# One turn of a two-stage attention and expert kernel in a new order of steps

### What is the reference?

```python
def _L0_xcond_ref(x_q, x_kv, t_vec, ...):
    xq = _ada_ln(x_q, t_vec, Wss_q, bss_q)
    xkv = _ada_ln(x_kv, t_vec, Wss_kv, bss_kv)
    q = (xq @ Wq + bq).reshape(B, Lq, nh, dh)
    kv = (xkv @ Wkv + bkv).reshape(B, Lkv, 2, nh, dh)
    k = kv[:, :, 0]
    v = kv[:, :, 1]
    scores = jnp.einsum('bqhd,bkhd->bhqk', q, k) / jnp.sqrt(jnp.float32(dh))
    attn = jax.nn.softmax(scores, axis=-1)
    out = jnp.einsum('bhqk,bkhd->bqhd', attn, v).reshape(B, Lq, H)
    return x_q + (out @ Wp + bp)
...
def _L1_xcond_ref(mix_hidden_states, global_anchor, prototype_bank, ...):
    x = mix_hidden_states
    nx = _layer_norm(x, ln_gamma, ln_beta)
    q = nx @ Wq
    k = prototype_bank @ Wk
    v = prototype_bank @ Wv
    scores = jnp.einsum('bth,bph->btp', q, k) * H ** (-0.5)
    weights = jax.nn.softmax(scores, axis=-1)
    evidence = jnp.einsum('btp,bph->bth', weights, v)
    anchor = jnp.broadcast_to(global_anchor[:, None, :], nx.shape)
    combined = jnp.concatenate([nx, evidence, anchor], axis=-1)
    router_logits = combined @ router_W + router_b
    router_probs = jax.nn.softmax(router_logits, axis=-1)
    h = jax.nn.silu(jnp.einsum('btc,ecr->bter', combined, e_w1) + e_b1)
    expert_out = jnp.einsum('bter,erh->bteh', h, e_w2) + e_b2
    routed = jnp.sum(expert_out * router_probs[..., None], axis=-2)
    g = jax.nn.sigmoid(jax.nn.silu(combined @ gate_w1 + gate_b1) @ gate_w2 + gate_b2)
    refined_delta = g * (routed @ out_w + out_b)
    return x + refined_delta
```

### Which lines change?

`turn_order` is written anew, and steps are cut finer so that they can be placed alone. The five rearrangements:

- x and the keys of the next pair become two chains: aggregation and power step are done for the four tiles of x first, then for the two of the keys; the transposes of x wait for x alone and come one unit before those of the keys; normalisation and modulation are spread over units 3 to 7 in steps of two or three ScalarE instructions, between the tanh and the copy of a unit (the normalisation stood behind the copy before).
- `load` of x moves from the start of the turn to its end, behind the gate of the third token tile, and loads two pairs ahead.
- The router's softmax (`route`) stays in two parts: the first read of the logits in unit 7, the rest (`("route", 1)`) in unit 9. `keep` moves from unit 10 to unit 12.
- The key scores are placed by hand, one to two at a time; the value products are two steps, numerators (`pvn`) and sums (`pvd`), mostly with a score in between.
- Near the turn's end, the transposed context (`ctr`, `ct_hi`) is taken ahead of the second softmax, and its remainder (`ct_lo`) between the maximum and the exponentials.

The arithmetic is the same. The core of the diff:

```diff

```

More of the change, by code:

```diff
@@ L232, in program @@
         ROW_SLOTS = 8
-        FIRST = [("power", 0), ("norm", 0), ("norm", 1), "split_ab", "trc", "tr1", "mod_c", "mod_c_lo", ("mod_x", 0), ("mod_x", 1), "x_hi", "x_lo",
-                 "kv", "kv_hi", "kv_lo", ("q", 0), ("q", 1), ("q_ev", 0), ("q_ev", 1), "q_hi", "q_lo", "stk", "stq", "split_n", "res", "ctr", "ct_hi", "ct_lo",
-                 "g", "g_hi", "g_lo"]
+        FIRST = [("power", 0), ("power", 1), *[("norm", t) for t in range(TT + 2)], "split_ab", "tr1", "trc", ("mod_c", 0), ("mod_c", 1), "c_hi", "mod_c_lo",
+                 ("mod_x", 0), ("mod_x", 1), "x_hi", "x_lo", "kv", "kv_hi", "kv_lo", ("q", 0), ("q", 1), ("q_ev", 0), ("q_ev", 1),
+                 "q_hi", "q_lo", "stk", "stq", "split_n", "res", "ctr", "ct_hi", "ct_lo", "g", "g_hi", "g_lo", ("load", 0, 1)]
         def turn_order(back, ahead):
@@ L242, in add, with hidden_unit, score @@
                     order.extend((s, 0, at) if isinstance(s, str) else (*s, at) for s in steps)
[L245 to L248, removed]
+            def hidden_unit(*steps):
+                add(*steps, at=-1)
+            def score(*units):
+                for u in units:
+                    add(("st", u), ("ex", u))
@@ L249, in turn_order @@
+            vector = {0: [("stats", 0)], 1: [("stats", 1), ("aggr", 0), ("power", 0)], 2: [("stats", 2), ("aggr", 1), ("power", 1)]}
+            scalar = {3: [("norm", 0), ("norm", 1)], 4: [("norm", 2), ("norm", 3)], 5: [("norm", 4), ("norm", 5)],
+                      6: [("mod_x", 0), ("mod_c", 0)], 7: [("mod_c", 1), "c_hi", ("mod_x", 1)]}
+            tensor = {4: ["tr1"], 5: ["trc"]}
+            hidden_unit(("hid", 0))
             for m in range(ROW_SLOTS):
                 units = range(m * MXU // ROW_SLOTS, (m + 1) * MXU // ROW_SLOTS)
-                add(("hid", m + 1), ("th", m), ("si", m), at=-1)
@@ L252, in turn_order @@
-                add(*between.get(m, ()), at=1)
+                hidden_unit(("hid", m + 1), ("th", m))
+                add(*scalar.get(m, ()), at=1)
+                hidden_unit(("si", m))
+                add(*vector.get(m, ()), at=1)
                 if m == 7:
-                    add("route", at=-1)
+                    add(("route", 0), at=-1)
                 add(*[("mxs", u) for u in units], *[("mxr", u) for u in units])
-                add(("hh", m), ("hl", m), at=-1)
-                add(*behind.get(m, ()), at=1)
@@ L259, in turn_order @@
[L259 to L263, removed]
+                hidden_unit(("hh", m), ("hl", m))
+                add(*tensor.get(m, ()), at=1)
+            add("x_hi", "x_lo", "mod_c_lo", at=1)
+            hidden_unit(("hid", 9), ("th", 8), ("si", 8))
             add("mt", "mt_hi")
@@ L265, in turn_order @@
             add("kv", "kv_hi", "kv_lo", at=1)
-            add(("hh", ROW_SLOTS), ("hl", ROW_SLOTS), at=-1)
+            hidden_unit(("hh", 8), ("hl", 8))
             add(("q", 0), at=1)
[L268 to L290, removed]
@@ new lines, in turn_order @@
+            score(0, 1)
+            hidden_unit(("th", 9))
+            add(("q", 1), ("q_ev", 0), at=1)
+            hidden_unit(("si", 9))
+            add(("q_ev", 1), at=1)
+            score(2, 3)
+            hidden_unit(("hh", 9), ("hl", 9), ("route", 1), ("hid", 10))
+            score(4, 5)
+            hidden_unit(("th", 10))
+            add("q_hi", "q_lo", at=1)
+            add(("pvn", 0))
+            hidden_unit(("si", 10))
+            score(6)
+            add(("pvd", 0))
+            hidden_unit(("hh", 10), ("hl", 10), ("hid", 11))
@@ new lines, in turn_order @@
+            add(("nrm", 0))
+            score(7, 8)
+            hidden_unit(("th", 11), ("si", 11), ("hid", 12))
+            score(9)
+            add(("pvn", 1))
+            hidden_unit(("hh", 11), ("hl", 11))
+            score(10)
+            add(("pvd", 1))
+            hidden_unit(("th", 12))
+            score(11)
+            hidden_unit(("si", 12), ("hid", 13))
+            add(("nrm", 1))
+            hidden_unit(("hh", 12), ("hl", 12), "keep")
+            score(12)
+            add(("pvn", 2))
@@ L292, in turn_order @@
+            score(13)
+            hidden_unit(("th", 13))
+            score(14)
+            add(("pvd", 2))
+            hidden_unit(("si", 13))
+            score(15)
+            hidden_unit(("hh", 13), ("hl", 13))
             vw = [[("vw", u), ("vw_hi", u), ("vw_lo", u)] for u in range(VWU)]
@@ L303, in turn_order @@
             add(("base", 1), ("gate", 1), ("out", 1), at=-1)
-            add("max2", "exp2")
+            add("ctr", "ct_hi", at=1)
+            add("max2")
+            add("ct_lo", at=1)
+            add("exp2")
             add("res", at=1)
-            add("ctr", "ct_hi", "ct_lo", at=1)
             add("w2")
@@ L310, in turn_order @@
             add("wtr")
-            add(("gate", 2), ("out", 2), ("l2", 3), at=-1)
+            add(("gate", 2), at=-1)
+            add("load", at=2)
+            add(("out", 2), ("l2", 3), at=-1)
             add("wt_hi", "wt_lo")
@@ L323, in last_order @@
                 if m == 4:
-                    order += [("route", 0, -1), ("keep", 0, -1)]
+                    order += [("route", 0, -1), ("route", 1, -1), ("keep", 0, -1)]
             for t in range(TT):
@@ L340, in run @@
             for step, u, ahead in order:
-                if step in parts:
+                if step in parts and j + ahead <= PAIRS - (step == "load"):
                     parts[step](j + ahead, u)
         def all_turns(eng, parts):
-            run(parts, [(s, 0, 0) if isinstance(s, str) else (*s, 0) for s in FIRST], 0)
+            run(parts, [(s, 0, 0) if isinstance(s, str) else (*s, 0)[:3] for s in FIRST], 0)
             run(parts, turn_order(False, True), 0)
@@ L472, in power1 @@
             def power1(j, u):
[L473 to L483, removed]
+                tiles = slice(0, TT) if u == 0 else slice(TT, TT + 2)
+                due(pool, d_mv, j, TT + 2, tiles.stop)
+                due(pool, g_rs, j - 1, 2, u + 1)
+                nc.gpsimd.tensor_tensor(vtmp[:, tiles], mv[:, tiles, 1], epsilon[:, tiles], ALU.add).then_inc(g_ve, 1)
+                due(pool, g_nm, j - 1, 2, u + 1)
+                nc.gpsimd.tensor_tensor(negmean[:, tiles], mv[:, tiles, 0], negone[:, tiles], ALU.mult).then_inc(g_neg, 1)
+                due(pool, g_ve, j, 2, u + 1)
+                due(pool, a_xn, j - 1, TT + 2, tiles.stop)
+                nc.gpsimd.tensor_tensor(rstd[:, tiles], vtmp[:, tiles], neghalf[:, tiles], ALU.pow).then_inc(g_rs, 1)
+                due(pool, g_rs, j, 2, u + 1)
+                due(pool, g_neg, j, 2, u + 1)
+                nc.gpsimd.tensor_tensor(shift[:, tiles], negmean[:, tiles], rstd[:, tiles], ALU.mult).then_inc(g_nm, 1)
             def residual(j, u):
@@ L585, in normalise @@
             def normalise(j, u):
[L586 removed]
+                due(act, g_nm, j, 2, 1 if u < TT else 2)
                 due(act, pe_trc, j - 1, 1, 1)
@@ L589, in normalise @@
                 due(act, pe_tr2, j - 2, KD, KD)
-                for t in range(TT - 1) if u == 0 else [TT - 1]:
-                    act.activation(xn[:, t, :], xin[:, t, :], ACT.Identity, scale=rstd[:, t:t + 1], bias=shift[:, t:t + 1])\
+                if u < TT:
+                    act.activation(xn[:, u, :], xin[:, u, :], ACT.Identity, scale=rstd[:, u:u + 1], bias=shift[:, u:u + 1])\
                        .then_inc(a_xn, 1)
-                for b in range(2) if u == 1 else []:
-                    act.activation(cn[0:NK, b, :], cin[0:NK, b, :], ACT.Identity, scale=rstd[0:NK, TT + b:TT + b + 1],
-                                   bias=shift[0:NK, TT + b:TT + b + 1]).then_inc(a_xn, 1)
+                else:
+                    act.activation(cn[0:NK, u - TT, :], cin[0:NK, u - TT, :], ACT.Identity, scale=rstd[0:NK, u:u + 1],
+                                   bias=shift[0:NK, u:u + 1]).then_inc(a_xn, 1)
             def modulate_x(j, k):
@@ L608, in x_hi, with modulate_c, c_hi @@
                 act.activation(feat[:, 0, :, :], x32[:, :, :], ACT.Copy).then_inc(a_xqh, 1)
-            def modulate_c(j, u):
+            def modulate_c(j, k):
                 due(act, pe_trc, j, 1, 1)
+                due(act, d_par, j, 1, 1)
                 due(act, d_kl, j - 1, 1, 1)
[L613 to L618, removed]
+                for b in range(2):
+                    lo = b * NK
+                    act.activation(kv32[:, k, lo:lo + NK], O[:, k * K2 + lo:k * K2 + lo + NK], ACT.Identity,
+                                   scale=parc[:, b, 2 * KD + k:2 * KD + k + 1],
+                                   bias=parc[:, b, 3 * KD + k:3 * KD + k + 1]).then_inc(a_kv, 1)
+            def c_hi(j, u):
                 due(act, a_kv, j, 2 * KD, 2 * KD)
@@ L708, in router_exp @@
             def router_exp(j, u):
+                if u == 0:
+                    return
                 due(act, d_lg, j, 3, 3)
@@ L731, in gate @@
```

(45 more changed lines are left out.)

16 lines of the change are left out of this document (8 added, 8 removed).

### Where does the old version spend its time?

How to read it: one execution, slowest core, us unless ns; L and a number is a source line. 1 busy time by engine, 2 the same in 40 slices (tenths; PEclk the granted TensorE clock), 3 DMA queues, 4 the chain that set the end, 5 groups by cost and what they waited for, 6 DMA issues and landing times.

```text
span 1613.4 us, 30483 instructions
## 1 busy us (share of the span) xinstructions
PE 1449.4 (90%) x11642; PEld 1006.2 (62%) x11642; DVE 1052.0 (65%) x2147; ACT 812.6 (50%) x1656; POOL 442.3 (27%) x426
## 2 busy tenths in 40 slices
PE   5848799999999999899999999998999999999997
PEld 3525557575666657576666757576675757566565
DVE  4445557576675857677676757676675757667464
ACT  1325463746455473745556373645547374554442
POOL 1010232324132332423132231414233242313132
PEclk9858899999999999999999999999999999999998
DMA  8120102011110102011110201111010201110000
GB/s 254 56 48 11 42 9 59 4 30 36 30 34 12 55 7 53 12 31 37 23 40 10 57 4 31 36 30 33 14 53 8 59 4 30 36 25 19 5 15 14
DMA packets 70066, 55.16 MB, mean 34 GB/s; under 512 B 27456, under 2 KB 66688, under 8 KB 69920
## 3 DMA queue, kind: packets, MB, share of 16 engines
q1 hardware_dynamic: 52640, 38.81, 9.4%
q10 hardware_dynamic: 17280, 14.40, 3.2%
HBM read 23.84 MB, written 8.62 MB: 20 GB/s over the span
## 4 chain that ended last, share of the span: by engine, by line
issue 31%; PE 30%; DVE 17%; ACT 11%; POOL 5%; DMA 4%; SPq 0%; ACTq 0%; POOLq 0%; DVEq 0%
PE H L1033 8%; PE S L1033 5%; DVE h L999 4%; DVE mx L893 4%; DMA xin<-in_x 4%; PE M L1033 3%; PE O L1033 3%; PE S L1185 3%; DVE acc L1015 2%; POOL hs L514 2%; ACT xn L591 2%; PE O L1202 2%; PE DN L1202 2%; POOL x1k L519 2%; PE DN L1033 2%
## 5 line engine op out<-in xcount | busy, mean ns | idle before, releaser
L514 POOL TENSOR_TENSOR hs<-h,hs 128x512 f16<-128x512 f32 x224 | 258.4, 1156 | 475.5 <-ACT hs L722 475.5
L1033 PE MATMUL H<-nx,w_n 128*128 128x512 f16 x1344 | 328.4, 380 | 31.2 <-DVE h L999 31.0
L999 DVE SCALAR_TENSOR_TENSOR h<-h,H 128x512 f32<-128x512 f32 x224 | 153.1, 683 | 208.7 <-ACT h L716 208.5
L1033 PEld LDWEIGHTS H<-nx,w_n 128*128 128x128 f16 x1344 | 124.2, 98 | 156.6 <-DVE h L999 46.0
L722 ACT ACTIVATE hs<-h 128x512 f16<-128x512 f32 x224 | 140.8, 629 | 133.1 <-DVE h L999 133.1
L1033 PE MATMUL H<-wt,vw 121*128 121x256 f16 x1344 | 183.8, 272 | 0.0
L662 ACT ACTIVATE probs<-S 120x512 f32<-120x512 f32 x256 | 145.7, 598 | 58.6 <-PE S L1185 58.4
L1033 PEld LDWEIGHTS H<-wt,vw 121*128 121x128 f16 x1344 | 130.8, 97 | 64.1
L716 ACT ACTIVATE h<-H 128x512 f32<-128x512 f32 x224 | 131.1, 585 | 69.4 <-PE H L1033 69.4
L1033 PE MATMUL S<-w_ev,ct 128*120 128x512 f16 (+1 forms) x768 | 160.6, 355 | 1.8
L893 DVE TENSOR_REDUCE mx<-S 128x4 f32<-128x480 f32 x256 | 154.8, 646 | 11.2 <-PE S L1163 10.8
(11 more groups left out here) (256 smaller groups left out, 2163.3 us busy)
## 6 DMA issues: line engine op xcount, KB each, us to landing
qst<-feat SPq DMA_DIRECT2D x192, 64.0 KB, 2.0
xin<-in_x ACTq DMA_DIRECT2D x16, 512.0 KB, 4.3
out<-x1k SPq DMA_DIRECT2D x16, 512.0 KB, 2.9
kst<-kvx SPq DMA_DIRECT2D x384, 15.0 KB, 1.8
cin<-in_ctx ACTq DMA_DIRECT2D x16, 240.0 KB, 4.8
probs<-in_L_xcond_e_w SPq DMA_DIRECT2D x6, 512.0 KB, 8.8
hs<-in_L_xcond_e_w SPq DMA_DIRECT2D x4, 512.0 KB, 10.5
qst<-mth SPq DMA_DIRECT2D x16, 128.0 KB, 3.0
```

The source lines that it names most:

```text
L514: nc.gpsimd.tensor_tensor(hs[:, 1, m, :], h32[:, m % 2, :], hs[:, 0, m, :], ALU.subtract).then_inc(g_hl, 1)
L999: nc.vector.scalar_tensor_tensor(h32[:, m % 2, :], h32[:, m % 2, :], 1.0, HB[m % 2][:, :], ALU.add, ALU.mult)\
L1033: mm = nc.tensor.matmul(bank, lhsT, rhs, start=first and n == 0, stop=last and n == len(pairs) - 1)
```

### What were the times without the change?

| | |
|---|---|
| time, median of 3 runs | 1615.83 us (1614.49 to 1618.68) |
| the profiled execution: its time, its span | 1615.25 us, 1613.4 us |
| busy: TensorE matmul, VectorE, ScalarE, GpSimd | 1449.4 us (90%), 1052.0 us (65%), 812.6 us (50%), 442.3 us (27%) |
| granted TensorE clock, mean | 0.973 |
| from GpSimd's power step of one turn to that of the next (800.88 to 892.64 us) | 91.76 us |

### Did it help?

The edit saved 4.8% of the run time.

The changed kernel takes 1536.87 us (median of four, 1535.81 to 1541.07) against 1615.34 us (median of four as well): a ratio of 0.9522 with a 95% interval of 0.951 to 0.9533, 78.5 us less. The fence of the diff ahead of the prediction is empty; this is its core. (The sentence on the router above it is also inexact: before, both parts stood in unit 7, and only the second one moves.)

A forecast was written before the change was run, and what follows sets the result against it. The prediction took TensorE to bound the turns; shorter waits for ct (15 us), maxima (5), h (10) and exponentials (6) summed to 36 us, less some 9 us for new waits: 27 us less, 1589 us, range 1562 to 1616 us.

The forecast's parts named there:

- TensorE bounds the turns, and no order can win more than about 85 us: Whole turns: TensorE busy 90.29 of 96.0 us, so any order wins at most some 85 us over 15 turns.
- The context remainder gives 15 us: Near the turn's end: with ct ahead of the exponentials, TensorE's wait of about 1.1 us a turn goes, 15 us.
- Only a third of TensorE's 31.0 us of waits for h goes, 10 us: Feed-forward units: ScalarE's norm steps before the copy, no longer before the next tanh, shorten waits for h by 10 us.
- A quarter of the 24.2 us for the exponentials goes, 6 us: Key scores: a product or unit between most pairs of scores takes 6 us off TensorE's waits for exponentials.
- Five us from VectorE's maxima: VectorE's maxima: without the load and router chain ahead of them, 5 us of TensorE's 7.6 us of waits goes.
- Nine us are lost again in new waits elsewhere: Whole kernel: some 9 us discounted from the 36 us sum for new waits that a shifted order makes elsewhere.
- The way to the slow side, copies too late for GpSimd and for the tanh two units on, 1635 us: Units: steps between tanh and copy delay copy, remainder and buffer, 1.5 us a turn, 1635 us; slower had chance 0.15.

### Why was the prediction wrong?

The direction was right, the time was not. I forecast 1589 us with a range of 1562 to 1616 us, 27 us less than before; the kernel took 1536.9 us, 78.5 us less.

**The main cause.** In the first eight feed-forward units of a turn, TensorE had idled 2.78 us of 28.10 us because of VectorE and ScalarE; now it idles 0.22 us of 24.68. The 3.4 us by which this stage is shorter are 51 us in 15 turns. With this part of the change, the earlier load and the later second half of the router alone the kernel took 1566.0 us, 50.1 us less than before. Three things in it are seen to matter:

- ScalarE's steps for the next pair run between tanh and copy of a unit, while VectorE writes h (that write frees TensorE's bank, and the copy reads it). Before, they stood behind the copy, and the two long waits for h of a turn, 0.80 and 1.02 us, came right behind them; by the starts of TensorE's units they cost 2.1 us a turn, an estimate of 32 us. With these steps behind the copy again the changed kernel took 1568.0 us, 31.2 us more. With the transposes also in unit 5, as before, it took 1582.0 us, 45.2 us more. In both runs most of the added wait (30.1 and 27.3 us) was at transposes that read a normalisation of their own unit. So they show what the whole arrangement is worth, and not the loop alone.
- The operands of the normalisation come early enough, as the tiles of x are aggregated and raised to the power a unit earlier and by themselves. With only the place of the steps changed in the kernel before, it took 1610.9 us, 5.0 us less than before: the normalisation waited 2.27 us for GpSimd's shift, in front of the copy. And the wait for the last maxima, behind VectorE's router chain, rose from 5.8 to 13.4 us.
- The load of x no longer holds VectorE in the turn's first unit. With the load alone put back to the start of the turn, the changed kernel took 1552.8 us, 15.9 us more. The normalisation did not wait for the shift there; VectorE itself was late, with its writes of h and its maxima.

The other 29 us came from the order of the key scores and value products and from the context remainder ahead of the exponentials: with both put back the kernel took 1566.0 us, and both old waits, 24.1 and 24.4 us, were back. The runs don't tell these two apart by time. By the lengths of one turn's stages they are 0.79 us and 1.00 us a turn, 12 and 15 us.

How much the later second half of the router and the earlier statistics of x each give by themselves was not tried; they are part of the 50 us.

ScalarE was busy for only 50% of the span before, and yet set TensorE's pace in these units. The Trainium skill, Perfetto Trace Analysis, Optimizing Scalar/DVE Operations, says that where ScalarE or VectorE aren't saturated but leave gaps on other engines, cutting their instructions up can let work finish sooner. The traces agree as far as they go; no run shows the finer cut apart from the new places.

**Step by step.**

- *TensorE bounds the turns, and no order can win more than about 85 us.* Right: the idle time of a turn fell from 5.72 to 0.85 us, and the change took 78.5 of the 85 us. As a bound it is not exact, since an interrupted stream also shows more busy time: in the first units 0.86 us of it went together with 2.56 us of idle time.
- *The context remainder gives 15 us.* Right: the wait fell by 15.0 us, from 24.6 to 9.6.
- *Only a third of TensorE's 31.0 us of waits for h goes, 10 us.* This is the largest mis-sized term: 27.5 us went. I had named a reason, that the normalisation stops delaying the next tanh, and then took a share of the wait that no row gave. The copies of two units with normalisation were 3.34 us apart before and 2.18 us after, and TensorE's unit (12 matmuls and its row maxima) needs 2.4 us. The loop had been longer than the unit and is now shorter, and there the wait went nearly whole. I had also overlooked the modulation of the keys, which stood behind a copy too and held TensorE longer (1.02 us) than the normalisation (0.80 us). Some 5.5 us of the 27.5 belong to the load: with it put back the waits for h were 9.0 us.
- *A quarter of the 24.2 us for the exponentials goes, 6 us.* Mis-sized as well: 22.8 us went. Before, the same pattern stood twice in a turn, two scores in a row and then the next one 0.74 us late. The new list puts a unit or a value product into each of these places, and the exponential of about 0.6 us fits under it. Reading the new list against those two places would have given nearly the whole. In time it is less: the stage of the scores is 0.79 us a turn shorter, 12 us, as the split value products take part of it back.
- *Five us from VectorE's maxima.* Nearly right for the wait I used: 4.4 us of 7.6. A second wait for the maxima, before their transposes, fell by 5.0 us more (5.8 to 0.8), and I had left it out.
- *Nine us are lost again in new waits elsewhere.* Wrong: the turn in the trace has two waits left, 0.4 us and 0.2 us. The discount rested on no row. A cost of about its size exists, but not as a wait: with the sums right behind their numerators TensorE was busy for 13.7 us less and waited 16 us more for exponentials. TensorE's busy time did not grow (1449.4 and 1445.0 us), because it shrank where waits went, by 0.86 us a turn in the first units.
- *The way to the slow side, copies too late for GpSimd and for the tanh two units on, 1635 us.* By its own terms, 1.5 us in each of 15 turns, this is 1638 us. The mechanism occurs, at small size: in the changed kernel ScalarE's tanh waits for GpSimd's remainder 14 times, 7.3 us in all, and TensorE's waits for h are 3.5 us. With the place moved alone it did harm through ScalarE instead, by the late shift.

In time and by stages, the first units were forecast to give 15 us (10 for h, 5 for the maxima) and gave 51; the scores 6 and gave 12; the context remainder 15 and gave 15; the discount of 9 us had nothing to stand for. That is the 78 us. The five falls of waits sum to nearly the same, 27.5 + 15.0 + 22.8 + 4.4 + 5.0 = 74.7 us, but partly by luck: they leave out the busy time that went with the waits in the first units (some 13 us in 15 turns), and the cost of the split value products (10 to 14 us), which nearly cancel. What failed was the share taken of the waits for h above all, then that for the exponentials and the discount, and not the reading of the bottleneck.

Where my experiments' expectations failed too: I had expected the waits for h to return when the normalisation goes behind the copy. They stayed at 3.5 us, and at 7.8 us with the transposes in unit 5, and 30.1 us and 27.3 us showed at the transposes, the first TensorE instruction that reads the late step. And I had expected little of the load's 1 us a turn to reach the end; 15.9 of 17.3 us did, because VectorE had no gap behind it.

### What carries over to other kernels?

When an engine loop such as tanh, write, copy is longer than the unit of the bottleneck engine, look for a gap inside the loop (here the 0.75 us in which ScalarE waited for VectorE) and put foreign steps there, not behind it; here, together with the earlier load, the wait went nearly whole (31.0 to 3.5 us) once the loop was shorter than the unit. Check first that the operands of what is moved are there by then: moved alone it gave 5 us, and taken back out of the finished kernel it cost 31 us. Check also which instruction reads the moved step, as the wait can show there. And where a bottleneck waits for several things with known sizes, size each by whether its cause ends before or after the bottleneck gets there, not by a round share.

### What did the hardware show that I had not expected?

VectorE's subtraction for the key features takes twice as long in the changed kernel, median 1381 ns in place of 651 ns. First the kernel before, then the changed one (durations min/median/max in ns):

```profile
L851 DVE TENSOR_TENSOR kvx<-kv,kvx x16: 649/651/657, 78.9 to 1398.7; 128x480 f16<-128x480 f32 x16
```

```profile
L889 DVE TENSOR_TENSOR kvx<-kv,kvx x16: 648/1381/1383, 79.1 to 1328.7; 128x480 f16<-128x480 f32 x16
```

In the changed kernel it falls on two GpSimd instructions. VectorE and GpSimd in one turn:

```profile
809.16 1.38 DVE L889 TENSOR_TENSOR kvx<-kv,kvx 128x480 f16<-128x480 f32 x1
```

```profile
808.88 1.16 POOL L541 TENSOR_TENSOR hs<-h,hs 128x512 f16<-128x512 f32 x1 [2.25 <-ACT hs L754]
809.99 2.55 POOL L525 TENSOR_TENSOR feat<-x,feat 128x1024 f16<-128x1024 f32 x1
```

GpSimd's first instruction ends at 810.04 and VectorE's at 810.54; GpSimd's next takes 2.55 us, against a median of 2.13 us before. With the normalisation behind the copy the same subtraction ran while GpSimd was idle, and took 0.66 us. The Trainium skill, SBUF — State Buffer, SBUF: two separate sides, says that a VectorE instruction with two SBUF inputs and a GpSimd instruction that reads SBUF lock each other out for a whole instruction. The trace agrees: 0.73 us more on one side, then 0.42 us on the other. It costs TensorE a little: from the transposes of the maxima to the next product, which reads this result, it is 0.62 us in the changed kernel (809.99 to 810.61) and 0.44 us with the normalisation behind the copy (826.83 to 827.27).

A change between fp32 and fp16 matmuls costs TensorE time. Sixteen fp32 matmuls of the numerators hold it for 1.00 us to the next start when fp16 scores follow (819.11 to 820.11), and 0.88 us when the fp32 sums follow (861.62 to 862.50 in the kernel before). A pair of fp16 scores takes 0.36 us ahead of fp32 work (820.11 to 820.47) and 0.27 us ahead of fp16 work (863.48 to 863.75). Three such round trips fewer for each of the 16 pairs make an estimate of 10 us by these differences (48 x 0.21 us); the run with joined sums had 13.7 us less busy time.
